# Graph network kernel, four message-passing layers: more slots of edges read by row transfers, with ScalarE's queue sharing them and addresses kept in bytes

## The diff under test

Four things change together. The row slots are 30, 25, 22 and 17 in place of 22, 14, 14 and 14, spread evenly from bin 3 or 4 to the last bin. SyncE reads 64, 80, 96 and 128 of the 128 rows (before: 72, 128, 128, 128), and ScalarE's queue the rest, in layers 0, 1 and 2; each cuts its share into chunks of at most `SP_CHUNK` or `ACT_CHUNK` rows, placed among its other work by `row_chunks` and `fetch_due`. The row addresses are kept as byte offsets, and table and buffer are seen as bytes, with the same number of bytes for each row. ScalarE's loop over layer 1 is written out, with chunks between its jobs.

```diff
-ROW_BINS = [list(range(6, T, 2)), *[[6 + 3 * n for n in range(14)]] * 3]
-ROW_SHARE = (72, P, P, P)
-ROW_CHUNK = (24, 32, 32, 32)
-ACT_CHUNK = 28
+ROW_FIRST = (3, 3, 4, 4)
+ROW_COUNT = (30, 25, 22, 17)
+ROW_BINS = [[first + (T - 1 - first) * n // (count - 1) for n in range(count)] for first, count in zip(ROW_FIRST, ROW_COUNT)]
+ROW_SHARE = (64, 80, 96, P)
+SP_CHUNK = (32, 27, 32, 32)
+ACT_CHUNK = (32, 24, 8, 32)
+SP_PACE = (10, 9, 10, 10)
+ACT_PACE = (10, 8, 8, 8)
 ROW_AHEAD = 12
-ROW_PACE = (9, 10, 10, 10)
...
+def row_chunks(layer, e0, e1, most, pace):
+    n = -(-(e1 - e0) // most)
+    cuts = [e0 + (e1 - e0) * i // n for i in range(n + 1)]
+    return [(s - ROW_AHEAD - (n - i) * pace, at, cuts[i], cuts[i + 1]) for at, s in enumerate(ROW_SLOTS[layer]) for i in range(n)]
...
         def fetch_rows(eng, kind, layer, at, e0, e1):
-            s, q, width, reads = ROW_SLOTS[layer][at], at % 2, ROW_WIDTHS[layer], ROW_READS[layer]
+            s, q, width = ROW_SLOTS[layer][at], at % 2, ROW_WIDTHS[layer]
             _, found = nc.values_load_multi_w_load_instructions(
                 row_ids[layer % 2 if layer < 2 else 0][s % CH:s % CH + 1, e0:e1],
-                engines=(kind,), min_val=0, max_val=(N_NODES - 1) * width,
+                engines=(kind,), min_val=0, max_val=(N_NODES - 1) * width * 4,
                 skip_runtime_bounds_check_because="a list names one of N_NODES nodes")
-            flat = table[layer].rearrange("n d -> (n d)")
-            home = row_home(layer, q).bitcast(F32) if layer < 2 else row_home(layer, q)
+            flat = table[layer].rearrange("n d -> (n d)").bitcast(U8)
+            home = row_home(layer, q).bitcast(U8)
             for e, first in zip(range(e0, e1), found):
-                row = flat[bass.ds(first, reads)].rearrange("(a d) -> a d", a=1)
+                row = flat[bass.ds(first, ROW_READS[layer] * 4)].rearrange("(a d) -> a d", a=1)
                 eng.dma_start(home[e:e + 1, :], row).then_inc(rows_in[layer][q], 16)
+
+        def fetch_due(eng, kind, layer, chunks, x):
+            while chunks and chunks[0][0] <= x:
+                begins, at, e0, e1 = chunks.pop(0)
+                if at not in begun[kind, layer]:
+                    rows_free(eng, layer, at)
+                    begun[kind, layer].add(at)
+                fetch_rows(eng, kind, layer, at, e0, e1)
@@ SyncE @@
             def rows_among(layer, store):
-                j = 0
-                for at, s in enumerate(ROW_SLOTS[layer]):
...
+                chunks = row_chunks(layer, 0, ROW_SHARE[layer], SP_CHUNK[layer], SP_PACE[layer])
                 if store is not None:
-                    for j in range(j, NJ):
+                    for j in range(NJ):
+                        fetch_due(sp, mybir.EngineType.SP, layer, chunks, STORED_AT[layer] + j * R - 1)
                         store(j)
+                fetch_due(sp, mybir.EngineType.SP, layer, chunks, SLOTS)
@@ ScalarE @@
+            chunks = [row_chunks(layer, ROW_SHARE[layer], P, ACT_CHUNK[layer], ACT_PACE[layer]) for layer in range(3)]
+            def rows_among(layer, x):
+                fetch_due(act, mybir.EngineType.Activation, layer, chunks[layer], x)
+            for j in range(NJ):
+                rows_among(0, R * j + 2 * R - 2)
                 root_0(j)
+                rows_among(0, R * j + 2 * R + 4)
                 normalize_0(j)
-            for j in range(NJ):
-                rows_0(j)
-                if j < len(ROW_SLOTS[0]):
-                    rows_free(act, 0, j)
-                    for e in range(ROW_SHARE[0], P, ACT_CHUNK):
-                        fetch_rows(act, mybir.EngineType.Activation, 0, j, e, e + ACT_CHUNK)
+            rows_among(0, SLOTS)
...
-            mlp1(0)
-            with act.Fori(1, NJ - 2) as j:
-                mlp1(j)
+            for j in range(NJ - 2):
+                at = R * (j + 1)
+                rows_among(1, at + 24)
+                if j > 0:
+                    root_out(j - 1)
+                    rows_among(1, at + 26)
                     normalize_1(j - 1)
+                rows_among(1, at + 30)
                 copy_pair(1, j)
+                rows_among(1, at + 38)
                 hidden_pair(j)
+                rows_among(1, at + 46)
                 root_in(j)
+            rows_among(1, SLOTS)
...
                 for k in quarters(r):
                     weigh(r, k)
+                    rows_among(2, group_of(r, k) * G)
...
-                v.tensor_scalar(row_ids[n][0:CH, :], mine, float(N_NODES - 1), float(WS), ALU.min,
+                v.tensor_scalar(row_ids[n][0:CH, :], mine, float(N_NODES - 1), float(WS * 4), ALU.min,
                                 ALU.mult).then_inc(sem["row_known"], 1)
```

More of the change, by code:

```diff
@@ L117 @@
 ROW_SLOTS = [[row_slot(b) for b in bins] for bins in ROW_BINS]
-assert all(share % chunk == 0 for share, chunk in zip(ROW_SHARE, ROW_CHUNK))
+assert all(len(set(bins)) == len(bins) for bins in ROW_BINS) and all(len(bins) <= 30 for bins in ROW_BINS)
 assert UC == BIN // 2 - 1 and all(s % BIN and s < SLOTS for slots in ROW_SLOTS for s in slots)
@@ L687, in nodes_of @@
             return slice(b * SB, b * SB + nt) if isinstance(b, int) else bass.ds(b * SB, nt)
+        begun = {(kind, layer): set() for kind in (mybir.EngineType.SP, mybir.EngineType.Activation) for layer in range(4)}
         block = ctx.enter_context(nc.Block())
@@ L1223, in _ @@
             root_0, normalize_0 = root_job(0), normalize_job(0, 0, 0)
-            def rows_0(j):
+            chunks = [row_chunks(layer, ROW_SHARE[layer], P, ACT_CHUNK[layer], ACT_PACE[layer]) for layer in range(3)]
[3 more added lines that the diff above has]
+                rows_among(0, R * j + 2 * R - 2)
                 root_0(j)
+                rows_among(0, R * j + 2 * R + 4)
                 normalize_0(j)
-            for j in range(NJ):
-                rows_0(j)
-                if j < len(ROW_SLOTS[0]):
-                    rows_free(act, 0, j)
-                    for e in range(ROW_SHARE[0], P, ACT_CHUNK):
-                        fetch_rows(act, mybir.EngineType.Activation, 0, j, e, e + ACT_CHUNK)
+            rows_among(0, SLOTS)
             root_in, root_out, normalize_1 = root_job(1), root_job(2), normalize_job(2, 1, 1)
-            def mlp1(j):
-                if not isinstance(j, int) or j > 0:
+            for j in range(NJ - 2):
+                at = R * (j + 1)
+                rows_among(1, at + 24)
+                if j > 0:
                     root_out(j - 1)
+                    rows_among(1, at + 26)
                     normalize_1(j - 1)
+                rows_among(1, at + 30)
                 copy_pair(1, j)
+                rows_among(1, at + 38)
                 hidden_pair(j)
+                rows_among(1, at + 46)
                 root_in(j)
-            mlp1(0)
-            with act.Fori(1, NJ - 2) as j:
-                mlp1(j)
+            rows_among(1, SLOTS)
             y, z = NJ - 2, NJ - 1
@@ L1288, in _ @@
             all_rounds(act, weighted_round)
+            assert not any(chunks)
             for j in (NJ - 2, NJ - 1):
```

## What the kernel has to compute

```python
edge_index = jnp.stack([src, dst])
# layer 0: h = x @ W.T + b; out[src] += h[dst]
x = _layernorm(x + _L0_gnn_ref(x, edge_index, L0_gnn_W, L0_gnn_b), axis=-1)
# layer 1: agg[dst] += h[src]; MLP; layer norm; relu
x = _layernorm(x + _L1_gnn_ref(x, edge_index, L1_gnn_W1, ...), axis=-1)
# layer 2: agg[src] += edge_weight * x[dst]; two matmuls, each with batch norm over all nodes and relu
x = _layernorm(x + _L2_gnn_ref(x, src, dst, edge_weight, ...), axis=-1)
# layer 3: attention per edge (h[tgt], h[nbr], edge features), softmax over each target's edges, weighted sum
x = _layernorm(x + _L3_gnn_ref(x, edge_attr_128, edge_index, ...), axis=-1)
return x
```

## Baseline

| | before |
|---|---|
| time, median of 3 | 5231.88 us (5231.68 to 5233.03) |
| span of the profiled execution | 5231.1 us |
| GpSimd (POOL) busy | 3745.4 us, 72% |
| VectorE (DVE) busy | 3424.1 us, 65% |
| TensorE (PE) busy | 3034.5 us, 58% |
| ScalarE (ACT) busy | 1582.5 us, 30% |
| indirect gathers of the four layers | 762 + 770 + 1540 |
| single-row transfers | 3376 + 2688 + 896 on SyncE's queue, 1232 on ScalarE's |

### One profiled run, no edit

How to read it: one execution, slowest core, us unless ns; L and a number is a source line. 1 busy time by engine, 2 the same in 40 slices (tenths; PEclk the granted TensorE clock), 3 DMA queues, 4 the chain that set the end, 5 groups by cost and what they waited for, 6 DMA issues and landing times.

```text
span 5231.1 us, 84111 instructions
## 1 busy us (share of the span) xinstructions
PE 3034.5 (58%) x13522; PEld 2431.3 (46%) x13522; DVE 3424.1 (65%) x11467; ACT 1582.5 (30%) x4870; POOL 3745.4 (72%) x3913
## 2 busy tenths in 40 slices
PE   5777777233434343545555546666666757777675
PEld 4555555133333333444444434445444545555554
DVE  9999999455555555666666645555554666766666
ACT  4222222000000000000100122222223657887777
POOL 7777777777777776777777757777775077777774
PEclk9898999556566655676677678778777979988888
DMA  4222222077777776777777723333332133444442
GB/s 118 73 79 79 70 80 74 14 206 229 230 233 229 229 233 195 214 220 219 219 220 219 223 88 106 108 108 107 108 108 77 45 105 108 112 113 114 113 112 77
DMA packets 317338, 734.23 MB, mean 140 GB/s; under 512 B 94658, under 2 KB 126105, under 8 KB 316808
## 3 DMA queue, kind: packets, MB, share of 16 engines
q0 software_dynamic: 222592, 608.26, 40.4%
q1 hardware_dynamic: 91752, 118.16, 7.5%
q10 hardware_dynamic: 2464, 2.54, 0.2%
HBM read 681.26 MB, written 47.38 MB: 139 GB/s over the span
## 4 chain that ended last, share of the span: by engine, by line
PE 26%; DMA 20%; DVE 17%; POOL 16%; issue 10%; ACT 6%; SPq 5%; DVEq 0%; ACTq 0%; POOLq 0%
PE ps L1605 19%; POOL ZT_parts L1031 9%; DMA ZT_parts<-table,meta_src 7%; DMA ZT_parts<-table,meta_dst 6%; DMA ZT<-table,meta_src 6%; POOL ZT L1031 5%; DVE meta_src L2203 4%; SPq L750 4%; ACT ZT L1364 2%; DVE meta_src L2206 2%; POOL rec_src L973 2%; DVE ps L2178 2%; PE ps L1665 2%; PE ps L1568 2%; DVE ZT L2180 2%
## 5 line engine op out<-in xcount | busy, mean ns | idle before, releaser
L1031 POOL DMA_INDIRECT ZT<-table,meta_src x1540 | 1481.2, 962 | 663.0 <-issue 323.8
L2297 DVE TENSOR_TENSOR ACC<-ps,ACC 128x256 f32 x2352 | 997.3, 424 | 769.9 <-PE ps L1605 499.6
L1605 PE MATMUL ps<-ZT_parts,xT_parts 128*128 128x256 f32 x3064 | 686.9, 408 | 496.2 <-DMA ZT_parts<-table,meta_src 271.3
L973 POOL DMA_INDIRECT rec_src<-ZT x784 | 757.7, 966 | 254.7 <-issue 233.2
L1031 POOL DMA_INDIRECT ZT_parts<-table,meta_dst x770 | 735.1, 955 | 249.0 <-issue 159.8
L1605 PEld LDWEIGHTS ps<-ZT_parts,xT_parts 128*128 128x128 f32 x3064 | 652.4, 318 | 523.7 <-DMA ZT_parts<-table,meta_src 283.5
L1031 POOL DMA_INDIRECT ZT_parts<-table,meta_src x762 | 722.5, 948 | 232.4 <-issue 159.2
L1605 PE MATMUL ps<-ZT,xT 128*128 128x256 f32 x1568 | 502.9, 491 | 139.3 <-DMA ZT<-table,meta_src 139.3
L1605 PEld LDWEIGHTS ps<-ZT,xT 128*128 128x128 f32 x1568 | 400.0, 258 | 245.0 <-DMA ZT<-table,meta_src 158.8
L1568 PE MATMUL ps<-ewW,xT 128*128 128x256 f32 x1568 | 492.1, 416 | 0.0
L1665 PE MATMUL ps<-ZT,xT 128*128 128x256 f32 x1650 | 442.4, 411 | 5.0 <-ACT xT L1385 3.8
(11 more groups left out here) (468 smaller groups left out, 5263.0 us busy)
## 6 DMA issues: line engine op xcount, KB each, us to landing
wide_parts<-table SPq DMA_DIRECT2D x3376, 2.0 KB
ZT<-table SPq DMA_DIRECT2D x2688, 1.0 KB
ACC<-in_edge_attr SPq DMA_DIRECT2D x108, 256.0 KB
ZT<-table,meta_src POOLq DMA_INDIRECT x1540
ACC<-in_edge_attr SPq DMA_DIRECT2D x88, 224.0 KB
wide_parts<-table ACTq DMA_DIRECT2D x1232, 2.0 KB
W<-table SPq DMA_DIRECT2D x896, 1.0 KB
rec_src<-ZT POOLq DMA_INDIRECT x784
```

Of the source, the lines that this page charges most:

```text
L973: pool.indirect_dma_start(rec_src, bass.IndirectOffsetOnAxis(ap=rec_of[0][:, c:c + 1], axis=0), pay_src[:, c, :], None).then_inc(scattered ...
L1031: pool.indirect_dma_start(slot(s), None, rows, bass.IndirectOffsetOnAxis(ap=ids[:, s, 0:1].bitcast(I32), axis=0)).then_inc(gathered[s // G ...
L1605: mm = nc.tensor.matmul(o, chosen, part, start=(i == 0), stop=(i == len(parts) - 1))
L2297: v.tensor_tensor(dst, slot_sum(j), dst, ALU.add).then_inc(sem["added"], 1)
```

## A guess before measuring

GpSimd's issue of indirect DMAs was taken to set the pace in all four gather stretches. Taking away 30 gathers saves 37.6 us, late first rows in layer 3 cost 2: 5231.9 - 37.6 + 2 = 5196 us, range 5188 to 5214.

## Timing with the edit

Slower: a run takes 1.1% more time than it did.

| | before | after |
|---|---|---|
| time, median | 5231.78 us (4 runs) | 5288.76 us (4 runs) |
| ratio, with 95% interval | | 1.0109 (1.0097 to 1.0121) |
| span of the profiled execution | 5231.1 us | 5286.5 us |
| indirect gathers of the four layers | 762 + 770 + 1540 | 754 + 759 + 1529 |

What follows compares the result with a forecast made beforehand.

Steps and rivals of the forecast that it cites:

- GpSimd's issue sets the pace, one fewer gather saves 1.25 us: All four gather stretches: GpSimd issues indirect DMAs at 1.25 to 1.27 us each; 30 fewer gathers save 37.6 us.
- the sum: Gathers taken away in the four layers, 8, 11, 8 and 3: 27 x 1.25 + 3 x 1.27 = 37.6 us.
- SyncE then needs 26, 33, 40 and 53 us: SyncE's time for its rows of one slot, per layer, against 31, 37, 41 and 54 us between row slots.
- The price of a row, 0.41 us: SyncE's queue: a row falls from 0.45 to about 0.41 us, as byte addresses drop the 33 ns multiplication.
- register loads: Part of SyncE's row cost: with register loads and gaps a row costs 57.52 / 128 = 0.45 us.
- layers 2 and 3 as the tight ones: SyncE needs 40 and 53 us where row slots stand 41 and 54 us apart; rings absorb some lateness.
- while rows land in time: Condition under which the added work, on two queues, was taken to be off the path.
- The rival that the prediction priced: Byte form saves nothing; SyncE about 2 us late per slot, layers 2 and 3: 70 us back, about 5265 us; slower 0.06.
- 2 us for late first rows in layer 3: Layer 3: a loss of 2 us, added to the forecast time, for first rows that come late.
- VectorE's 38.1 us of waits for rows: VectorE's waits before the change, cited as leaving GpSimd's pace unharmed, so that rings absorb some lateness.

## Review

### Why the prediction was wrong

The prediction was 5196 us (5188 to 5214), faster; the kernel measured 5288.76 us, ratio 1.0109 (1.0097 to 1.0121).

**The main cause.** In layer 1 SyncE reads its 80 rows of a row slot in chunks that start at row numbers 0, 26 and 53. The second and third register load took 5.9 us each where one from 0 took 1.9 to 2.6, so a row slot cost SyncE about 40 us, and row slots stand 37 us apart on average. From its first load to its last, 1038.9 us, SyncE took 42 us for each of the 25 row slots, its stores of the next table included, and waited little (7.7 us for TensorE, 8.2 us for VectorE): its queue set the length of the layer. SyncE fell behind until TensorE waited for rows (89.6 us in 12 waits, the longest 27.9), the ring of 24 slots filled, and GpSimd waited for TensorE. Its stores of the next table came late as well. Layer 1's gathers took 1035.1 us where they had taken 968.6, and the step to layer 2 61.7 us where it had taken 38.4. With nothing changed but SyncE's chunks (four of 20, starting at multiples of 4) the kernel took 5227.26 us, 62 us less, and the step to layer 2 was 38.9 us.

The 37 us are an average. By the rounding of `ROW_BINS` three pairs of row slots lie in neighbouring bins, 16 slots or 19 us apart, and the others 32 or 34 slots, 39 to 41 us. The longest wait, 27.9 us, stands ahead of the second slot of such a pair. With chunks of 20 TensorE didn't wait for rows at these places either. No run has the slow loads with an even spacing, so what the pairs add is not shown.

**A second limit lay behind the first, in the same stretch.** ScalarE's two chunks of 24 rows, 9 us each with their load, fell ahead of the copy and of the relu of the MLP in layer 1 where a row slot's bin was odd. TensorE waits for both in its fixed order, so 32 slots took 47 us (the spacing of the normalizations at 2705.99 and 2752.53 us) where they had taken 39 (2722.98 and 2761.89 before), for eight row slots in a row. There, from about 2500 to 2790 us, ScalarE was the slower of the two: from 2600 to 2700 us GpSimd passed 66 gathers in place of 80, and TensorE waited 28.8 us for ScalarE and for no row. In all TensorE waited 100.5 us for the copy and 28.3 us for the relu, more than for rows. Yet this didn't add to the first limit, as SyncE could catch up meanwhile: with ScalarE's layer 1 rows replaced by two plain DMAs (of rows that are not the edges'), and SyncE's loads still slow, the kernel took 5289.05 us, no less, and TensorE waited 285.4 us for rows. It came out once SyncE kept up: with chunks of 20 alone layer 1 took 994.8 us; with ScalarE's rows replaced as well, 953.8 us and 5182.39 us in all. With chunks of 20 and the row slots moved to 23 even bins, ScalarE's chunks as large as they were, layer 1 took 956.1 us and the kernel 5184.65 us. The last two kernels keep the other three layers as changed.

**GpSimd's issue sets the pace, one fewer gather saves 1.25 us: right where rows came in time.** Layer 0 lost 8 gathers and 8.6 us. Layer 2 with its dense part lost 8 and 10.9 us. With layer 1's rows put back as they were, the kernel took 5198.84 us, where the 19 gathers that the other layers lost give 5231.8 - 23.8 = 5208 us by the sum. Layer 1 itself, once both limits were gone, lost 11 gathers and 14.8 us (968.6 to 953.8).

**The step that failed: "SyncE then needs 26, 33, 40 and 53 us".** The price of a row, 0.41 us with its share of the load, came from chunks of 32 that start at multiples of 32, and from 57.52 us that hold three of a row slot's four loads. It held or was a little high where loads are fast: 80 rows took 33 us in chunks of 20, and 128 rows took 48.2 us, or 50.4 with the first of their four loads, where the forecast had 53. For layer 1 as it was built, the 33 us was 40 us, because the term "register loads" was carried over to chunks with other starts. That made SyncE's queue the pace of the layer, which the prediction had off the path. That one term was mis-sized by 2 x 3.7 us for a row slot. The prediction checked layers 2 and 3 as the tight ones; the layer that broke was the one with 4 us to spare.

**The step that was missing: ScalarE's queue as part of a path.** The prediction put both queues off the path "while rows land in time". With SyncE in chunks of 20 TensorE no longer waited for any row, and the kernel was still 45 us slower than with ScalarE's rows replaced (5227.26 against 5182.39 us): what ScalarE's issues delayed was ScalarE's own next job, which TensorE needed.

**The rival that the prediction priced**, a slower kernel of 5265 us, was put in layers 2 and 3, by a byte form that saves nothing. Its mechanism, SyncE late for row slots and the ring not able to hide it, is what happened, in layer 1 and for another reason. Its 70 us were too small by the prediction's own figures: 57.5 us against the 54 between row slots of layer 3, and 43 against 41 in layer 2, give 16 x 3.5 + 21 x 2 = 98 us. The byte addresses saved more than was forecast: 128 rows went from 57.52 to 48.23 us, 73 ns a row, where the forecast had counted about 40.

**A term on the good side was missing.** The prediction added 2 us for late first rows in layer 3, and took VectorE's 38.1 us of waits for rows there as harmless. Layer 3 lost 3 gathers, 3.8 us by the sum, but its gathers took 11.2 us less and the end behind them 6.1 us less. Before, VectorE had waited those 38.1 us; after, it waited for no row. GpSimd's longest wait for TensorE there was 4.4 us before and 0.3 us after. How much of the 13.5 us beyond the sum that explains was not tested. The kernels with both limits of layer 1 gone, at 5182 and 5185 us, lie 11 to 14 us under the 5196 that was forecast, and under its range, so without its main mistake the forecast would have missed on the other side.

### What to carry to other kernels

Price a helper queue chunk by chunk, with all that the chunk does (loads, moves, issues), and compare it with the time between its deadlines, the shortest as well as the average; a few us of excess in each period aren't hidden by a ring, only put off until it is full. When work is put on an engine's queue, look at what stands next on that queue and who waits for it, and place it by the phase of those jobs. A stall can have two limits one behind the other: here mending the first showed the size of the second, and taking away the second alone showed nothing.

### What the runs showed of the hardware

A load of 24 to 32 row numbers from one SBUF row into registers took 1.7 to 2.2 us (medians) when it started at a multiple of four numbers (16 bytes), and 5.7 to 5.9 us when it started at number 26, 27, 53 or 54. The count of registers did not decide it: 27 numbers from 0 took 2.15 us, 27 from 27 took 5.90, and 26 from 54 took 5.73. In the changed kernel all 50 loads from 26 and 53 took 5.7 to 6.6 us, and the 25 from 0 took 1.9 to 2.6. Every fast load of these kernels starts at a multiple of four; the longest of them in any run took 4.6 us, in layer 0.

The Trainium skill, "SBUF — State Buffer", Specifications (TRN2), gives SBUF cachelines of 16 bytes, with a penalty for each crossing to a new line. The boundary that the loads show is the same 16 bytes, but one more crossing doesn't account for the difference: 27 numbers from 0 touch seven lines of 16 bytes and 27 from 27 touch eight (27 to 53 lies in fours 6 to 13), one more, and the second took 3.75 us longer. The Trainium skill, "Runtime: NRT & Kernel Launch", Instruction fetch mechanics, puts a register load at about 200 ns for each register, from HBM; the slow loads here, from SBUF, come to 5.9 / 27 = 0.22 us for each register, the short one to 2.15 / 27 = 0.08 us. Why the start makes this difference no run here shows.

TensorE's clock was granted at 0.57 in the stretch with 66 gathers in 100 us, between the 0.5 of 1.2 GHz and the 1.0 of 2.4 GHz; before, it was 0.74 in the same 100 us. TensorE stood idle there for ScalarE's copy and relu, 28.8 us. In layer 0 of the same kernel GpSimd passed 80 gathers in 100 us at 0.55. No run takes apart whether the lower clock added to the loss in layer 1, where TensorE has the matmuls of the MLP as well; with the two limits gone layer 1 was back at 80 gathers in 100 us, at 0.67 to 0.72.
